# Two stacked layers with quantised weights: steps 1 to 4 in a new order, and the value given back past the scaling from step 6 on

**Profile.** The page is one execution under the profiler, slowest core; times in us unless marked ns, Lnnn a source line. Parts: engine busy times, 40 slices in busy tenths (PEclk is TensorE's granted clock), DMA queues, the critical chain, the costliest instruction groups (busy, mean ns, idle before and its releaser), DMA issues.

```text
span 344.3 us, 4439 instructions
## 1 busy us (share of the span) xinstructions
PE 312.4 (91%) x1480; PEld 262.0 (76%) x1480; DVE 177.0 (51%) x309; ACT 150.3 (44%) x243; POOL 98.2 (29%) x97
## 2 busy tenths in 40 slices
PE   1455499799999999999999999999999999999996
PEld 1344488588788788888888888888888888888884
DVE  6999999999999996431430320420420420410000
ACT  3896996977988853361420310310310411400100
POOL 0799998559649653000000000000000000000000
PEclk9999699999999999999999999999999999999999
DMA  6971011100113005005261151331341530310111
GB/s 202 329 263 64 31 32 62 32 32 30 59 35 123 0 2 176 7 5 179 94 213 61 69 177 61 105 139 61 110 154 41 149 156 0 122 62 18 45 61 61
DMA packets 13186, 31.17 MB, mean 91 GB/s; under 512 B 2290, under 2 KB 7666, under 8 KB 12146
## 3 DMA queue, kind: packets, MB, share of 16 engines
q1 hardware_dynamic: 13170, 30.98, 25.9%
HBM read 22.58 MB, written 8.39 MB: 90 GB/s over the span
## 4 chain that ended last, share of the span: by engine, by line
PE 81%; POOL 6%; DVE 4%; issue 3%; ACT 3%; DMA 1%; SPq 0%; ACTq 0%; DVEq 0%; POOLq 0%
PE acc L1024 16%; PE acc L1025 16%; PE acc L1026 16%; PE acc L944 7%; PE acc L945 6%; PE acc L946 6%; PE ps_u L1016 4%; ACT mask L520 2%; PE acc L1032 2%; PE ps_d L901 2%; DVE q_ps L764 2%; POOL norm L436 1%; POOL w_lo L414 1%; POOL norm L431 1%; PE q_ps L1026 1%
## 5 line engine op out<-in xcount | busy, mean ns | idle before, releaser
L1024 PE MATMUL acc<-m_hi,x_hi 128*128 128x512 f32 x240 | 93.5, 389 | 0.0
L1025 PE MATMUL acc<-m_lo,x_hi 128*128 128x512 f32 x240 | 93.5, 389 | 0.0
L1026 PE MATMUL acc<-m_hi,x_lo 128*128 128x512 f32 x240 | 93.4, 389 | 0.0
L764 DVE SCALAR_TENSOR_TENSOR q_ps<-mask,dcb,q_ps 128x512 f32<-128x512 uint8 x96 | 71.5, 745 | 1.1
L520 ACT ACTIVATE mask<-norm,negbrk 128x512 uint8<-128x512 f32 x96 | 61.2, 715 | 4.7 <-POOL norm L436 3.7
L866 DVE COPY y<-acc 128x512 f32<-128x512 f32 x15 | 10.4, 691 | 100.5 <-PE acc L1032 100.5
L1026 PEld LDWEIGHTS acc<-m_hi,x_lo 128*128 128x128 f32 x240 | 45.0, 188 | 9.4
L1024 PEld LDWEIGHTS acc<-m_hi,x_hi 128*128 128x128 f32 x240 | 45.1, 188 | 9.2
L1025 PEld LDWEIGHTS acc<-m_lo,x_hi 128*128 128x128 f32 x240 | 45.1, 188 | 9.0
L944 PE MATMUL acc<-w_hi,weff_hi 128*128 128x512 f32 x120 | 47.5, 396 | 3.8 <-issue 3.8
L945 PE MATMUL acc<-w_lo,weff_hi 128*128 128x512 f32 x120 | 47.2, 393 | 0.0
(11 more groups left out here) (108 smaller groups left out, 421.3 us busy)
## 6 DMA issues: line engine op xcount, KB each, us to landing
x_raw<-xT SPq DMA_DIRECT2D x8, 1024.0 KB, 4.8
y_out<-y SPq DMA_DIRECT2D x15, 512.0 KB, 2.6
stage<-w SPq DMA_DIRECT2D x8, 512.0 KB, 6.0
b_raw<-lora_b SPq DMA_DIRECT2D x64, 64.0 KB, 2.2
wraw<-weight SPq DMA_DIRECT2D x14, 256.0 KB, 3.0
stage<-weight SPq DMA_DIRECT2D x2, 256.0 KB, 6.3
stage<-lora_a SPq DMA_DIRECT2D x8, 64.0 KB, 2.6
y_out<-y SPq DMA_DIRECT2D x2, 256.0 KB, 2.0
```

The lines of the kernel that those rows point to most:

```text
L764: v.scalar_tensor_tensor(out=bank, in0=mask[:, k % 2, n - 1, :], scalar=dcb[:, n:n + 1], in1=bank, op0=ALU.mult, op1=ALU.add).then_inc(sel ...
L1024: t_.matmul(bank, x_hi[s][:, i, tok], m_hi[:, i, cols], start=(i == 0), stop=False)
L1025: t_.matmul(bank, x_hi[s][:, i, tok], m_lo[:, i, cols], start=False, stop=False)
L1026: t_.matmul(bank, x_lo[s][:, i, tok], m_hi[:, i, cols], start=False, stop=False)
```

**Starting point.**

| | before |
|---|---|
| median of 3 runs | 349.45 us (349.16 to 349.47) |
| the profiled execution | 346.47 us |
| its span in the profile | 344.3 us |
| TensorE busy | 312.4 us (91%) |
| VectorE busy | 177.0 us (51%) |
| ScalarE busy | 150.3 us (44%) |
| GpSimd busy | 98.2 us (29%) |
| mean granted TensorE clock | 0.99 |

**Reference program.**

```python
# x: (8, 256, 1024) float32; weight, W: (1024, 1024); GROUP = 128
lora_delta = lora_B @ lora_A * 0.5                     # lora_B (1024, 64), lora_A (64, 1024)
cb = codebook / max(abs(codebook))                     # 8 levels
scale = exp(scale_log)                                 # one for each row and group of 128 columns
normalized = (weight + lora_delta) / scale             # by groups
quantized = cb[searchsorted((cb[:-1] + cb[1:]) / 2, normalized, side='left')]
w = (quantized - normalized) + normalized
w_eff = w * scale + lora_delta
x = x + x @ w_eff.T
A, B = lora_A1[adapter_indices], lora_B1[adapter_indices]   # rank 16, one adapter for each batch
x = x + x @ W + (x @ A) @ B
```

**Change tried.** On ScalarE, the copies of delta for steps 5 and 6 move ahead of the masks of step 3 and of the masks of step 4, and the rounding of W's rows 4 and 5 is put between the halves of step 3's masks. On GpSimd, the scaling of step 3 and two diagonal additions move ahead of the low part of W's row 2. On TensorE, steps 0 to 2 run as three passes, each with its own waits, instead of step 0 alone. From step 6 on, VectorE doesn't add norm again; GpSimd adds the unscaled weight sum to delta, ahead of the scaling of that sum, so that the last multiply-add gives it back.

```diff
+        FOLD = 6
+        def subtracted(k):
+            return 2 * min(k, FOLD) + max(k - FOLD, 0) + 1
+        def restored(k):
+            return subtracted(k) + (1 if k < FOLD else 0)
...
             def normalise(k):            # GpSimd
...
                 if k >= NN:
-                    pool.wait_ge(passed, 2 * (k - NN + 1))
+                    pool.wait_ge(passed, restored(k - NN))
                 n = norm[:, k % NN, :]
                 g.tensor_tensor(n..., delta..., raw_weight(k), ALU.add).then_inc(wsum_g, 1)
                 wsum_wait(pool, k)
+                if k >= FOLD:
+                    d = delta[:, k % ND, :]
+                    g.tensor_tensor(d, d, n, ALU.add).then_inc(folded, 1)
+                    pool.wait_ge(folded, k - FOLD + 1)
                 n4 = n.rearrange("p (t g c) -> p t g c", t=OP, g=QI)
                 g.tensor_tensor(n4, n4, groups(rscale, k), ALU.mult).then_inc(norm_ready_g, 1)
...
             low(A1)                      # GpSimd
-            low(W[2])
-            normalise(3)
             diag(4)
             diag(5)
+            normalise(3)
+            low(W[2])
             low_weff(1)
...
             high_weff(1)                 # ScalarE
-            masks(3, range(NM))
             copy_delta(5)
-            for piece in (W[4], W[5]):
-                high(piece)
+            high(W[4])
+            masks(3, range(0, 3))
+            high(W[5])
+            masks(3, range(3, NM))
+            copy_delta(6)
             masks(4, range(0, 2))
             high_weff(2)
             masks(4, range(2, NM))
-            copy_delta(6)
...
             def dequantise(k, n):        # VectorE
                 if n == 0:
-                    dve.wait_ge(passed, 2 * (k + 1))
+                    dve.wait_ge(passed, restored(k))
+                    if k >= FOLD:
+                        dve.wait_ge(folded, k - FOLD + 1)
...
                 count(i, 1)
-                plus_norm(i - 1)
+                if i - 1 < FOLD:
+                    plus_norm(i - 1)
...
-            def accumulate_first():
+            def accumulate_by_parts(k):  # TensorE
+                j = k % NJ
+                weff_hi_wait(pe, k)
                 for t in range(OP):
+                    high_wait(pe, W[j * OP + t])
...
+                for t in range(OP):
+                    low_wait(pe, W[j * OP + t])
...
+                weff_lo_wait(pe, k)
...
...
-            accumulate_first()
+            accumulate_by_parts(0)
             high_wait(pe, A0[1])
             low_wait(pe, A0[1])
             delta_product(4)
             accumulate_u(0)
             delta_product(5)
+            for k in (1, 2):
+                delta_product(k + 5)
+                accumulate_by_parts(k)
+                accumulate_u(k)
             pe.wait_ge(ident_made, 1)
-            for k in range(1, STEPS):
+            for k in range(3, STEPS):
```

More of the change, by code:

```diff
@@ L139, in two_layers @@
         eye_added = sem("eye_added")
+        folded = sem("folded")
         mask_ready = sem("mask_ready")
@@ L775, in plus_norm @@
                 bank = q_ps[k % 2][:]
-                dve.wait_ge(passed, 2 * k + 1)
+                dve.wait_ge(passed, subtracted(k))
                 v.tensor_tensor(bank, bank, norm[:, k % NN, :], ALU.add).then_inc(passed, 1)
@@ L843, in low_x @@
                 if first(b):
-                    dve.wait_ge(passed, 2 * STEPS)
+                    dve.wait_ge(passed, restored(LAST))
                 v.tensor_tensor(x_lo[slot][:].rearrange("p t c -> p (t c)"), x_raw[slot][:],
@@ L951, in accumulate @@
                     accumulate_u(k)
-            def accumulate_first():
-                weff_hi_wait(pe, 0)
+            def accumulate_by_parts(k):
+                j = k % NJ
+                weff_hi_wait(pe, k)
                 for t in range(OP):
-                    w_ready(t)
+                    high_wait(pe, W[j * OP + t])
                     for i in range(QI):
-                        hi = weff_hi[:, 0, t, i * P:(i + 1) * P]
                         for h in range(2):
[L961 to L964, removed]
+                            t_.matmul(acc[2 * i + h][:], weff_hi[:, k % 3, t, i * P:(i + 1) * P],
+                                      w_hi[:, j * OP + t, h * HB:(h + 1) * HB], start=(k == 0 and t == 0), stop=False)
+                for t in range(OP):
+                    low_wait(pe, W[j * OP + t])
+                    for i in range(QI):
+                        for h in range(2):
+                            t_.matmul(acc[2 * i + h][:], weff_hi[:, k % 3, t, i * P:(i + 1) * P],
+                                      w_lo[:, j * OP + t, h * HB:(h + 1) * HB], start=False, stop=False)
+                weff_lo_wait(pe, k)
                 for t in range(OP):
                     for i in range(QI):
-                        lo = weff_lo[:, 0, t, i * P:(i + 1) * P]
                         for h in range(2):
-                            t_.matmul(acc[2 * i + h][:], lo, w_hi[:, t, h * HB:(h + 1) * HB], start=False, stop=False)
+                            t_.matmul(acc[2 * i + h][:], weff_lo[:, k % 3, t, i * P:(i + 1) * P],
+                                      w_hi[:, j * OP + t, h * HB:(h + 1) * HB], start=False, stop=False)
             def turn_u(half):
```

**After the run.** Run time went up by 0.62%.

| | before | after |
|---|---|---|
| median of 13 runs each | 349.16 us (346.43 to 349.56) | 350.31 us (349.98 to 352.35) |
| the profiled execution | 346.47 us | 350.01 us |
| its span in the profile | 344.3 us | 348.2 us |
| VectorE busy | 177.0 us | 175.3 us |
| GpSimd busy | 98.2 us | 110.7 us |

The changed kernel is slower: the ratio of the runs is 1.0062, with a 95% interval of 1.0036 to 1.0088. The two traces differ by more, 3.9 us of span. The medians differ by only 1.15 us because the kernel before takes one of two times: of 45 executions timed in this study, 16 took 346.0 to 346.7 us and 29 took 348.2 to 349.6 us, and its trace is of one of the short ones.

What follows compares the result with a forecast made beforehand. The prediction took GpSimd, without a gap from about 18 to 58 us, to hold TensorE back through the low halves and the scaling ahead of the masks. Sum: 349.45 + 1.2 + 1.0, about 351.6 us, range 349.2 to 353.4.

Steps and rivals of the forecast that it cites:

- The addition of step 6 delays step 4 by about 1.2 us: GpSimd's extra addition, 1.29 us, between step 6's sum and scaling makes masks wait; TensorE starts step 4 about 1.2 us later.
- About 1.0 us more where rows of the product are split, because neighbouring stretches have room: Behind step 4, 1.3 us more overfills GpSimd, busy 6.92 of 7.00 us; roughly 1 us over two such stretches.
- VectorE's ten additions of 0.68 us are worth nothing: VectorE, though fully busy, loses ten additions; step 4's wait went through GpSimd's scaling and the masks, so saving counted nothing.
- Little of what the new order gains early reaches the end: TensorE runs about 5 us earlier ahead of a low-rank product, then waits for step 3's low half near 54.0 us.

**Why the prediction was right.**

The forecast was 351.6 us, 2.2 us over the median before; the changed kernel took 350.31 us, 1.15 us over the median before in the same session. The main cause of the slowdown is GpSimd's new addition of 1.28 us in five of the ten steps: in step 6, whose scaling ScalarE's masks are waiting for, and in steps 10, 11, 14 and 15, in which GpSimd also splits a row of the product and has no gap ahead of the next low half (the low part of a step's weights, which TensorE needs to go through that step). The fold is GpSimd's addition in place of VectorE's. With the new order alone the kernel took 346.07 us (span 344.0), with the fold in all ten steps 350.31 us (348.2), with the fold in steps 7, 8, 9, 12 and 13 alone 346.53 us (344.3). With the fold in steps 6, 10, 11, 14 and 15 alone it took 352.02 us (350.2), and TensorE's waits ahead of steps 7, 11 and 12 (1.35, 0.99 and 1.87 us) were those of the changed kernel (1.35, 0.98 and 1.82); 1.6 us of its longer span go with a stretch of step 4 at the lower clock.

- **The addition of step 6 delays step 4 by about 1.2 us: right.** Step 4 began 0.83 us later than in the short execution before (1.14 us, counted from the first matmul). Against the new order alone, its low half began 1.19 us later (62.73 against 61.54). (In the long execution before, step 4 itself came late, at the same 64.24 us as in the changed kernel, for a reason told below.)
- **About 1.0 us more where rows of the product are split, because neighbouring stretches have room: the overfilling was right, the room was not.** It was 3.08 us: 1.36 us by step 7, 0.80 between steps 8 and 11 and 1.00 by step 12, less 0.08 ahead of step 8. Two such steps stand next to each other each time. In the first pair GpSimd needs 8.4 us for a step for which TensorE needs about 6.7, and goes on to the next without a gap. The room behind the first pair gave little back: TensorE, busy there, was 2.19 us behind at step 7 and still 2.11 at step 8.
- **VectorE's ten additions of 0.68 us are worth nothing: right.** Left out with nothing put in their place, they changed the span by 0.0 us and the time by 0.28 us, though VectorE was busy 6.7 to 7.0 of every 7 us from 63 to 126 us without them, and 7.0 with them. The Trainium skill, in "Perfetto Trace Analysis", section "Identifying the Most-Contended Engine", says to take the engine with the highest occupancy first. By that rule, applied to the stretch of the steps, VectorE's saving would have counted, and this case's runs disagree. In the changed kernel, the chain of work that ended last went, from 62 to 125 us, from TensorE's low-rank product over ScalarE's masks and roundings and GpSimd's row splits, sums, additions and low halves back to TensorE; no instruction of VectorE stands in it.
- **Little of what the new order gains early reaches the end: right in the trace of the short execution, wrong for the median.** There TensorE, forecast to run about 5 us earlier, reached step 3 early and then waited 4.81 us for the low half of step 3, and the new order alone gained 0.3 us of span. But it took the median from 348.21 to 346.07 us, because 29 of 45 executions before were about 2.4 us longer. In the one of them that was traced, a stretch of step 1 and one of step 4 ran at the lower clock, the latter behind a wait of 2.25 us; with the new order alone that wait was gone. Against that long execution the changed kernel lost only 1.5 us of span. The forecast started from the median and read all its rows from a trace that took 3 us less than that, without asking for the difference.

So the direction and its mechanism were foreseen, but that the sum of 2.2 us came near was luck: two errors offset each other, a loss on GpSimd that was put 2 us too low, and a gain of about 2 us on the median that was left out.

**What to carry to other kernels.**

Moving an operation to an engine that is 29% busy is free only in the stretches where that engine waits and nothing waits for what stands behind the new work: read its gaps step by step, ahead of each result that another engine waits for. An engine that is always busy needn't be the one that sets the pace; leave its work out in one run before paying for its relief. When the profiled execution and the median differ by as much as the change is expected to bring, find out first what the executions do differently.

**What the runs showed of the hardware.**

A wait of TensorE of about 2 us can be followed by a stretch at the lower clock in some executions and not in others. In the kernel before, waits of 2.37 and 2.25 us ahead of the same step were followed by mean clocks of 1.00 and 0.76 from 63 to 70 us, and its times lie at two levels 2.4 us apart (medians 346.5 and 348.95 us). Such a stretch cost about 1.6 us in each of three traces (behind waits of 2.25, 2.04 and 1.83 us), and nothing where the slower matmuls filled a later wait, as with the new order alone. The Trainium skill, in "TensorE: Matmul & The Clock Gate", section "HAM oscillation — how this bites in real kernels", describes bursts of matmuls that start cold after TensorE has waited for a DMA. The traces agree in kind, though TensorE waits for GpSimd here: with the new order alone the mean clock was 0.67 from 55 to 62 us, behind the wait of 4.8 us ahead of step 3.

Where instructions of VectorE and GpSimd that read two operands out of SBUF overlapped, one or the other took longer. In the kernel after, VectorE's split of a row of W took 2.95 us, and GpSimd's low half next to it 2.41 us where others take 1.41:

```profile
32.14 2.95 DVE L695 TENSOR_TENSOR w_lo<-stage,w_hi 128x1024 fp32r<-128x1024 f32 x1
...
31.64 2.37 POOL L425 TENSOR_TENSOR w_lo<-stage,w_hi 128x1024 fp32r<-128x1024 f32 x1
33.95 2.41 POOL L460 TENSOR_TENSOR weff_lo<-quan,weff_hi 128x256 fp32r<-128x256 f32 x2
```

In the kernel before the same split took 1.22 us, and the GpSimd scaling that ran beside it 2.17 us instead of 1.04:

```profile
32.47 1.22 DVE L679 TENSOR_TENSOR w_lo<-stage,w_hi 128x1024 fp32r<-128x1024 f32 x1
...
32.42 2.17 POOL L436 TENSOR_TENSOR norm<-norm,rscale 128x512 f32<-128x512 f32 x1
```

The Trainium skill, in "SBUF — State Buffer", section "Who interferes with whom", says that a VectorE instruction with two SBUF inputs and a GpSimd instruction that reads SBUF contend; the rows agree. With it goes that VectorE had no lead into step 3 in the new order: its split ended at 35.09 us instead of 33.69. No run took this overlap away, so what it costs in the end is not shown.
